# Dense masks applied on TensorE and gathered rows summed on VectorE in a 32-batch product-key tower

**Profile.** The page is one execution under the profiler, slowest core; times in us unless marked ns, Lnnn a source line. Parts: engine busy times, 40 slices in busy tenths (PEclk is TensorE's granted clock), DMA queues, the critical chain, the costliest instruction groups (busy, mean ns, idle before and its releaser), DMA issues.

```text
span 3967.4 us, 78590 instructions
## 1 busy us (share of the span) xinstructions
PE 3433.8 (87%) x23981; PEld 2643.6 (67%) x24363; DVE 3091.1 (78%) x14050; ACT 1911.7 (48%) x5255; POOL 2243.4 (57%) x2410
## 2 busy tenths in 40 slices
PE   5636999999999999999999999999999999999854
PEld 4524777776777776776777777777776777777743
DVE  5757788888888888888888888888888888887523
ACT  1014555555555555554555555555555555555410
POOL 0035766666666666666666666666666666666403
PEclk9999999999999999999999999999999999999955
DMA  4112444444444444444444444444444444444412
GB/s 113 40 27 80 134 118 118 119 118 114 116 115 113 120 119 122 124 117 118 117 117 117 113 115 114 119 119 121 125 116 119 117 118 115 114 115 127 115 24 38
DMA packets 250104, 430.62 MB, mean 109 GB/s; under 512 B 81977, under 2 KB 83172, under 8 KB 248992
## 3 DMA queue, kind: packets, MB, share of 16 engines
q1 hardware_dynamic: 181152, 289.10, 25.1%
q0 software_dynamic: 68608, 137.08, 14.1%
HBM read 421.15 MB, written 5.24 MB: 107 GB/s over the span
## 4 chain that ended last, share of the span: by engine, by line
PE 52%; DVE 31%; issue 6%; ACT 6%; POOL 2%; DMA 1%; DVEq 0%; SPq 0%; ACTq 0%; POOLq 0%
PE psD L1653 16%; PE psF L1646 12%; PE psH L1687 5%; DVE weight L950 5%; DVE topi L905 2%; PE psB L1463 2%; POOL mem L641 2%; DVE mem L940 2%; PE psE L1711 2%; DVE hot L887 1%; ACT diag L1357 1%; PE psF L1642 1%; ACT mem L1330 1%; DVE tail_y L688 1%; PE psB L1576 1%
## 5 line engine op out<-in xcount | busy, mean ns | idle before, releaser
L641 POOL DMA_INDIRECT mem<-in_kv_table,row_now x2048 | 2097.8, 1024 | 676.3 <-issue 598.9
L1653 PE MATMUL psD<-mem,weight 128*128 128x128 f32 x8192 | 1152.8, 284 | 127.8 <-DVE weight L950 72.8
L1653 PEld LDWEIGHTS psD<-mem,weight 128*128 128x128 f32 x8192 | 1024.9, 193 | 291.2 <-DVE weight L950 125.2
L1330 ACT ACTIVATE mem<-psF 128x512 f32<-128x512 f32 x1024 | 610.0, 596 | 1182.8 <-PE psF L1646 1176.7
L1646 PE MATMUL psF<-mem,pick 128*128 128x512 bf16 x3010 | 835.6, 384 | 26.3 <-ACT mem L1330 4.2
L1357 ACT ACTIVATE diag<-ident,w_now 128x128 f32<-128x128 f32 x2048 | 652.0, 395 | 1.5 <-DVE w_now L1042 1.4
L1687 PEld LDWEIGHTS psH<-diag,mem 128*128 128x128 f32 x4096 | 498.9, 192 | 41.5 <-issue 5.0
L1687 PE MATMUL psH<-diag,mem 128*128 128x128 f32 x4096 | 500.2, 275 | 4.1 <-DMA mem<-in_kv_table,row_now 4.1
L1646 PEld LDWEIGHTS psF<-mem,pick 128*128 128x128 bf16 x3072 | 298.7, 99 | 282.3 <-ACT mem L1330 29.5
L950 DVE SCALAR_TENSOR_TENSOR weight<-psF,mem 128x512 f32<-128x512 f32 x512 | 349.2, 682 | 121.3 <-ACT mem L1330 111.9
L609 POOL TENSOR_TENSOR tick_pool<-ones 128x1 f32<-128x1 f32 x188 | 38.4, 204 | 677.7 <-DVE row_now L1034 569.8
(11 more groups left out here) (385 smaller groups left out, 5254.6 us busy)
## 6 DMA issues: line engine op xcount, KB each, us to landing
mem<-in_kv_dense SPq DMA_DIRECT2D x1024, 256.0 KB
mem<-in_kv_table,row_now POOLq DMA_INDIRECT x2048
mem<-in_L_tok_leaf_ids SPq DMA_DIRECT2D x4, 2048.0 KB, 10.7
mem<-in_L_tok_op_ids SPq DMA_DIRECT2D x4, 896.0 KB, 10.0
slots_x<-hid SPq DMA_DIRECT2D x4, 320.0 KB, 3.9
ex_in<-slots_x SPq DMA_DIRECT2D x8, 160.0 KB, 2.8
slots_y<-mem SPq DMA_DIRECT2D x8, 160.0 KB, 2.2
mem<-in_L_ffn_w SPq DMA_DIRECT2D x16, 64.0 KB, 2.2
```

The source lines that it names most:

```text
L641: pool.indirect_dma_start(out=got[:, h, k, :], out_offset=None, in_=t["kv_table"], in_offset=bass.IndirectOffsetOnAxis(ap=row_now[:, q, c: ...
L1330: A.activation(expd[:, a % 2, :], score_bank, ACT.Exp).then_inc(exp_done, 1)
L1653: mm = T.matmul(psD[:, head(h)], weight[:, a % 2, head(h)], table[:, a % SLOTS_T, h, :], start=(a == 0 and h == 0), stop=(a == TILES - 1 a ...
```

**Timings so far.**

| what | value |
|---|---|
| time, median of 3 runs | 3967.78 us (3967.06 to 3973.16) |
| the profiled execution's own time | 3969.14 us |
| its span in the trace | 3967.4 us |
| TensorE busy (matmuls) | 3433.8 us, 87% |
| TensorE weight loads (overlap matmuls) | 2643.6 us, 67% |
| VectorE busy | 3091.1 us, 78% |
| ScalarE busy | 1911.7 us, 48% |
| GpSimd busy | 2243.4 us, 57% |
| mean granted clock of TensorE | 0.965 of full speed |

**Reference program.**

```python
NUM_KEYS = 64; NUM_KV = NUM_KEYS ** 2
q = (x @ Wq_pk).reshape(b, n, P, HEADS, DIM_KEY).transpose(2, 0, 1, 3, 4)
sim = jnp.einsum('pbnhd,pkhd->pbnhk', q, pk_keys)
scores, idx = jax.lax.top_k(sim, PK_TOPK)
idx0 = idx[0]
idx1 = idx[1] * NUM_KEYS
index = (idx0[..., :, None] + idx1[..., None, :]).reshape(b, n, HEADS, PK_TOPK * PK_TOPK)
score = (scores[0][..., :, None] + scores[1][..., None, :]).reshape(b, n, HEADS, PK_TOPK * PK_TOPK)
final_scores, pk_idx = jax.lax.top_k(score, FINAL_TOPK)
final_indices = jnp.take_along_axis(index, pk_idx, axis=-1)
final_scores = jax.nn.softmax(final_scores, axis=-1)
...
k = jnp.einsum('bnhk,bnhkd->bnhd', kv_scores, keys_table[ind])
v = jnp.einsum('bnhk,bnhkd->bnhd', kv_scores, values_table[ind])
```

**Patch.**

- Dense heads: ScalarE makes a penalty relu(17 - margin) of each margin tile, in bfloat16, in a ring of four; TensorE adds -16384 times it to the score in PSUM as a fourth product; ScalarE's exp then writes the weight itself, in a ring of four. VectorE's mask product is gone. Margins are expanded four tiles ahead and scores two, each in two banks.
- Gathered heads: VectorE sums the rows with their weights, 16 dependent steps a head on 128x128; ScalarE's diagonals and TensorE's products with them are gone. Four transposes then bring the sums to psE instead of psH.
- The products with `band` write 32 partitions instead of 128, alternating between two quads.
- All turns are set anew.

```diff
+RING = 4
+FORBID = -16384.0
...
-BAND = 2 * KEYS - KG
+BAND = 32 - KG
...
+QUAD = 32
...
-HN, Q, S, PEAK, SCALE, PT, ATT, EMBED, XT, SIM = 1, 2, 3, 5, 7, 7, 8, 9, 10, 11
-LISTS = (13, 15, 16, 17, 17, 19, 19, 19, 19, 19, 22, 23, 25, 25, 26, 27, 27, 28, 28, 31)
-CANDS = (0, 1, 2, 3, 6, 6, 6, 7, 7, 7, 7, 8, 8, 9, 10, 10, 11, 14, 14, 15, 16, 16, 16)
-WEIGHTS, COMMIT = 19, 21
-TRAITS, W_EXP = 6, 10
-SPREADS, HOTS, SUMS, MARGIN = (19, 20, 21), (20, 22, 24), (22, 24), 28
-S1, PEAK1, SCALE1, P1T, ATT1, Q1, LN1, HK, KVR = 12, 13, 15, 15, 16, 18, 17, 17, 19
-WKV, EXW, MIX_T, RO, LN2, H2, KK, SG, MERGE, XM, GATE = 21, 21, 22, 22, 24, 24, 27, 28, 30, 30, 31
-LOGITS, GATE_EXP, PICK, CUM, SLOT, KV_OUT, VAL = 0, 0, 2, 2, 4, 4, 6
-DIAGS = ((0, 2, 3), (5, 5, 7, 7), (11, 11, 12), (14, 15, 16, 16))
-MIXES = ((5, 6), (9, 13), (16, 17), (21, 22))
+HN, Q, S, PEAK, SCALE, PT, ATT, EMBED, XT, SIM = 0, 3, 4, 5, 6, 7, 8, 8, 10, 11
+LISTS = (13, 14, 18, 18, 18, 19, 19, 19, 19, 19, 22, 23, 23, 26, 26, 28, 28, 28, 29, 30)
+CANDS = (0, 1, 2, 2, 2, 3, 4, 5, 5, 5, 5, 7, 7, 7, 8, 8, 9, 11, 11, 12, 15, 16, 17)
+WEIGHTS, COMMIT = 17, 20
+TRAITS, W_EXP = 9, 11
+SPREADS, HOTS, SUMS, MARGIN = (19, 20, 22), (21, 22, 24), (24, 26), 26
+S1, PEAK1, SCALE1, P1T, ATT1, Q1, LN1, HK, KVR = 12, 12, 13, 15, 15, 18, 17, 18, 19
+WKV, EXW, MIX_T, RO, LN2, H2, KK, SG, MERGE, XM, GATE = 21, 21, 23, 25, 25, 26, 27, 28, 29, 30, 31
+LOGITS, GATE_EXP, PICK, CUM, SLOT, KV_OUT, VAL = 0, 0, 2, 2, 3, 4, 6
+MIXES = (0, 5, 8, 23)
+GOT_OUT = 3
...
-        expd = lend(P, 2, DH * P, lent=lent_dense)
-        weight = sb("weight", [P, 2, DH * P])
+        penalty = lend(P, RING, DH * P, dt=BF16, lent=lent_dense)
+        kv_got = early[:, 0:2 * GH * P].rearrange("p (q g d) -> p q g d", q=2, g=GH)
+        weight = sb("weight", [P, RING, DH * P])
...
-        wz_now = sb("wz_now", [P, DH])
+        wz_now = sb("wz_now", [P, 2, DH])
...
-        score_bank, margin_banks = psF[:, 0:512], (psF[:, 512:1024], psA[:, :])
+        score_banks, margin_banks = (psF[:, 0:512], psF[:, 512:1024]), (psA[:, :], psH[:, :])
...
+            st.inc(pool.memset(lowest[:, :], float(TOPK + 1)))
...
-                        pool.wait_ge(kv_psum, b * GH + (h + 1 - GH))
+                        pool.wait_ge(got_mixed, b * GH + (h + 1 - GH))
...
-            def dense(b):
-
-                for a in range(TILES):
-                    yield a
-                    dve.wait_ge(exp_done, b * TILES + (a + 1))
-                    V.scalar_tensor_tensor(weight[:, a % 2, :], margin_banks[a % 2], float(TOPK),
-                                           expd[:, a % 2, :], ALU.is_gt, ALU.mult).then_inc(weighed, 1)
-                    yield
+            def mix(b, q):
+
+                st = Steps(dve, dve_mix)
+                for g in range(GH):
+                    for k in range(TOPK):
+                        yield MIXES[g] + k // 2
+                        if k == 0:
+                            if g == 0:
+                                dve.wait_ge(w_now_ready, b + 1)
+                            dve.wait_ge(gathered[g], b * 256 + 256)
+                            if g == 0 and not (isinstance(b, int) and b < 2):
+                                dve.wait_ge(kv_gotT_psum, b - 1)
+                            i = V.tensor_scalar(kv_got[:, q, g, :], got[:, g, 0, :], w_now[:, g, 0:1], None, ALU.mult)
+                        else:
+                            st.settle()
+                            i = V.scalar_tensor_tensor(kv_got[:, q, g, :], got[:, g, k, :], w_now[:, g, k:k + 1], kv_got[:, q, g, :], ALU.mult, ALU.add)
+                        if k < TOPK - 1:
+                            st.inc(i)
+                            yield
+                        else:
+                            i.then_inc(got_mixed, 1)
+                st.restart()
...
-                    dve.wait_ge(kv_psum, b * GH - GH)
+                    dve.wait_ge(got_mixed, b * GH - GH)
...
-            def carry(b):
-                yield HN
+            def carry(b, q):
+
+                yield 0
                 if not (isinstance(b, int) and b == 0):
-                    dve.wait_ge(kv_tok_ready, b)
-                V.tensor_copy(wz_now[:, :], wz[:, 0:DH])
+                    dve.wait_ge(got_mixed, b * GH)
+                V.tensor_copy(wz_now[:, q, :], wz[:, 0:DH])
                 V.tensor_copy(w_now[:, :, :], w_next[:, DH:H, :]).then_inc(w_now_ready, 1)
...
-                stages = [dense(b)]
+                stages = [mix(b, q)]
...
-                weave(*stages, carry(b))
+                weave(carry(b, q), *stages)
...
+            A.activation(forbid_b[:, :], ident[:, :], ACT.Copy, scale=FORBID)
...
+            def mark_tile(b, a):
+
+                act.wait_ge(mark_psum, b * TILES + (a + 1))
+                if a > RING - 1 or not (isinstance(b, int) and b == 0):
+                    act.wait_ge(tile_psum, b * TILES + (a + 1 - RING))
+                A.activation(penalty[:, a % RING, :], margin_banks[a % 2], ACT.Relu, scale=-1.0, bias=lowest[:, :]).then_inc(marked, 1)
+
             def exp_tile(b, a):
+
                 act.wait_ge(tile_psum, b * TILES + (a + 1))
-                A.activation(expd[:, a % 2, :], score_bank, ACT.Exp).then_inc(exp_done, 1)
+                if a > RING - 1 or not (isinstance(b, int) and b == 0):
+                    act.wait_ge(tile_mixed, b * TILES + (a + 1 - RING))
+                A.activation(weight[:, a % RING, :], score_banks[a % 2], ACT.Exp).then_inc(weighed, 1)
             def dense(b, last=False):
-                for a in range(2, TILES if last else TILES + 2):
-                    yield a - 2
-                    exp_tile(b, a)
-
-            def finish(b):
+                for a in range(TILES):
+                    yield a
+                    if a + 2 < TILES:
+                        exp_tile(b, a + 2)
+                    elif not last:
+                        exp_tile(b + 1, a + 2 - TILES)
+                    yield
+                    if a + 4 < TILES:
+                        mark_tile(b, a + 4)
+                    elif not last:
+                        mark_tile(b + 1, a + 4 - TILES)
+
+            def finish(b, q):
                 act.wait_ge(tile_mixed, b * TILES + TILES)
                 act.wait_ge(w_now_ready, b + 1)
                 for h in range(DH):
-                    i = A.activation(kv_tok[:, h, :], psD[:, h * P:(h + 1) * P], ACT.Copy, scale=wz_now[:, h:h + 1])
+                    i = A.activation(kv_tok[:, h, :], psD[:, h * P:(h + 1) * P], ACT.Copy, scale=wz_now[:, q, h:h + 1])
                 i.then_inc(kv_tok_ready, 1)
                 yield KV_OUT
                 act.wait_ge(kv_tokT_psum, b + 1)
                 copy(kvT[:, 0:DH, :], psE[:, :].rearrange("p (h t) -> p h t", t=P), kv_ready)
-            def mix(b):
-                for g in range(GH):
-                    for k in range(TOPK):
-                        yield DIAGS[g][k * len(DIAGS[g]) // TOPK]
-                        if k == 0:
-                            if g == 0:
-                                act.wait_ge(w_now_ready, b + 1)
-                            if g >= 2:
-                                act.wait_ge(kv_psum, b * GH + (g - 1))
-                        i = A.activation(diag[:, g % 2, k, :], ident[:, :], ACT.Copy, scale=w_now[:, g, k:k + 1])
-                    i.then_inc(diag_ready, 1)
-                yield MIXES[GH - 1][1] + 1
-                act.wait_ge(kv_psum, b * GH + GH)
-                copy(kvT[:, DH:H, :], psH[:, :].rearrange("p (h t) -> p h t", t=P), kv_ready)
+            def out_got(b):
+                yield GOT_OUT
+                act.wait_ge(kv_gotT_psum, b + 1)
+                copy(kvT[:, DH:H, :], psE[:, :].rearrange("p (h t) -> p h t", t=P), kv_ready)
...
+            mark_tile(0, 0)
+            mark_tile(0, 1)
             exp_tile(0, 0)
+            mark_tile(0, 2)
             exp_tile(0, 1)
+            mark_tile(0, 3)
...
-                stages = [finish(b - 1)] if not isinstance(b, int) or b > 0 else []
-                stages += [dense(b, last), mix(b)]
+                stages = [finish(b - 1, 1 - q)] if not isinstance(b, int) or b > 0 else []
+                stages += [dense(b, last)]
+                if not isinstance(b, int) or b > 0:
+                    stages += [out_got(b - 1)]
...
-                    for g in range(GROUPS):
-                        first = BAND - (c * KEYS + g * KG)
-                        mm = T.matmul(psB[:, 0:512], band[c][:, first:first + P], key_hot[:, g, :],
-                                      start=(c == 0 and g == 0), stop=(c == 1 and g == GROUPS - 1))
+                    for k in range(GROUPS):
+                        g = k // 2 + (k % 2) * GROUPS // 2
+                        row = c * KEYS + g * KG
+                        quad, first = row - row % QUAD, BAND - row % QUAD
+                        mm = T.matmul(psB[quad:quad + QUAD, 0:512], band[c][:, first:first + QUAD], key_hot[:, g, :],
```

(112 more changed lines are left out.)

**Outcome.** Change in run time: -7.4%.

The changed kernel took 3676.39 us (median of four executions, 3670.39 to 3680.0), against 3967.42 us before on the same chip: a ratio of 0.926, 95% interval 0.925 to 0.928. The profiled execution took 3675.39 us, its span is 3673.7 us.

The account below looks back on a forecast made before the run. VectorE, in its order, was to end last: 89 us of work plus about 11 of idle, a batch of about 99.5 us; 8.5 us saved over 31 batches, 265 us, gave 3703 us. Expected 3705 us, between 3600 and 3820.

Parts of the forecast that it names:

- narrow band products: On TensorE, band products alternating between two output quads may overlap; eight took 1.89 us, so up to 2 us saved.
- The sum: Per batch: TensorE 90 to 93 us plus 3, VectorE 89 plus about 11, GpSimd 91; VectorE ends last, about 99.5 us.
- 11 of its 17 us of idle: On VectorE, about 11 of 17 us of idle a batch stay, kept by its other chains.
- TensorE less 7 to 10 us of work a batch: TensorE's net: diagonal products go (15.6 us), penalty products add 7 us, transposes 1 us, band products save up to 2 us.
- VectorE's 64 steps at about 0.29 us, with 2 us between them: VectorE's gathered sums: 64 operations of about 0.29 us, 19 us, plus some 2 us of settling between them.
- VectorE out of the chain from the dense tiles' exp to their weights: VectorE leaves the exp-to-weights chain, so its waits there, 4.8 us a batch, go, and TensorE's for weights too.
- The 4.8 us of the forecast: VectorE's waits in the chain from exp to weights, 4.8 us a batch, forecast to go.
- ScalarE trades 21 us of diagonals for 32 relus of 0.6 us: On ScalarE, 21 us of diagonals are replaced by 32 relus of 0.6 us each.
- A floor of 91 us a batch by GpSimd's gathers: GpSimd waited 160 of 1000 us for rows, so it needs 91 us a batch: a floor close by.
- The prediction's strongest way to a slower kernel: VectorE stands 10 us a batch at a late gathered head, holding the tail and next rows: 4010 us; slower 0.06.

**Why the prediction was right, and what it did not see.**

**Main cause.** The kernel went from 3967 to 3676 us because a batch went from 108.2 to 98.9 us. TensorE was the fullest engine, busy 100.1 us a batch. It lost the gathered sums, gained the penalty product and now works 91.4 us. VectorE gave its mask product away for the sums, an even trade, 90.4 to 88.1 us, and now ends last. With half of VectorE's sums left out the kernel took 3554 us; with TensorE's penalty product left out it took 3673 us, no change. So VectorE's order sets the time now. TensorE's products between VectorE's steps are still 27% of the chain that ended last, and their speed counts, as the narrow band products below show. The gain needed both the new division of work and the new turns: the division at the turns of before took 4045 us, and the turns with the division of before 4660 us.

**What the exchange does to the work.** Each half was run alone, in one execution. With the mask alone moved to TensorE the kernel took 4036 us, with TensorE busy 105 us a batch. With the sums alone moved to VectorE it took 4298 us, with VectorE busy 107 us a batch. Only together does neither engine rise. The times of these two do not show that each half loses, since they ran at the turns of before, where the whole exchange lost as well. Their busy times say more. The whole exchange kept VectorE busy 88 us and TensorE 91 us a batch at the new turns, and 89 and 95 us at the old ones, so these hang on turns by up to 3 us. That leaves each half at most 1 to 3 us under the old batch of 108.2 us at the turns where it was timed. That no placement makes one half pay is argued from this; neither half was run at other turns.

**And it needs the turns.** The prediction gave the new turns no term. With all the changed work at the turns of before the kernel took 4045 us, 1.8% slower than before, and with the new turns on the old work 4660 us. So neither the exchange nor the placement gives the gain; the pair does. The exchange lowers what the engines must do, and the placement decides how much they stand: at old turns TensorE waited 5.9 us a batch for the tail's norm on VectorE and 4.9 us for two more results of its tail, and VectorE stood 2.9 and 2.3 us for TensorE and ScalarE. The sum came out because it assumed, with no reason given, that VectorE would keep 11 of its 17 us of idle. It kept 98.9 - 88.1 = 10.8 us, but the runs show that this was the work of the placement, not a property of the chains: at old turns VectorE was idle 22 us a batch. So that step was right in size by luck. Which tuple does it stays open: among the new turns, the sums put back to their old turns cost 139 us; among the old turns, the sums put to their new ones gave 39 us.

**Term by term.**

- The prediction's sum has small slips. VectorE's 91 us less 22 plus 19 plus 2 is 90, not 89; with 11 us of idle that is 101, not 99.5; and 31 times 8.5 us is 264, not 265. By its own terms the forecast would have been about 3750 us, further from the measured 3676 us. VectorE's work measured 88.1 us a batch.
- TensorE less 7 to 10 us of work a batch: measured 8.7, of which some work now runs at the lower clock.
- VectorE's 64 steps at about 0.29 us, with 2 us between them, 20.6 us a batch: about right in what they cost, though not in how long one lasts. A scalar_tensor_tensor on 128x128 takes 0.347 us, so the 64 steps come to 22 us; the estimate was taken from another operation, a tensor_tensor product of that size at 273 ns. But records on VectorE overlap, and busy time counts an overlap once (lines below). One step starts 0.07 us before the operation ahead of it ends. Four steps in a row, each waiting for the last, take 1.50 us and start 0.38 us apart. With 32 of the 64 steps left out, VectorE's busy time fell by 9.9 us a batch, 0.31 us for each. The Trainium skill (VectorE: DVE Perf Modes, The TRN2 errata) has (N + 151) / 0.96 ns for an add of two fp32 tensors, as an estimate 291 ns at N = 128; the trace has 273 ns for the product before (L1030) and 292 ns for the same one after (L1049), and the 347 ns of the scalar_tensor_tensor is longer.
- VectorE out of the chain from the dense tiles' exp to their weights: right. TensorE waited 20.5 us in 1000 for weights before and 5.4 after, and VectorE no longer waits for that exp, which had cost it 3.8 us a batch (35.4 us in 1000). The 4.8 us of the forecast were all of its idle before the mask products.
- ScalarE trades 21 us of diagonals for 32 relus of 0.6 us: they take 0.69 us, 22 us a batch. It hardly matters: ScalarE has 4% of the chain that ended last.
- A floor of 91 us a batch by GpSimd's gathers: close by, as said. With half of VectorE's sums left out, GpSimd waited for rows only 15 us in 1000, at a batch of 94.2 us.
- The prediction's strongest way to a slower kernel, VectorE standing 10 us a batch at a gathered head that lands late: did not come. The first steps of the four heads' sums waited 0.2 us a batch for their weights and nothing for a gather.

Records of VectorE behind the third point, from the changed kernel:

```profile
1600.51 0.28 DVE L1118 TENSOR_TENSOR ysr<-num,kvr 64x128 f32<-64x128 f32 x1
1600.72 0.34 DVE L965 SCALAR_TENSOR_TENSOR early<-mem,w_now,early 128x128 f32<-128x128 f32 x1
...
1609.46 1.50 DVE L965 SCALAR_TENSOR_TENSOR early<-mem,w_now,early 128x128 f32<-128x128 f32 x4
```

**Narrow band products.** The prediction had them save up to 2 us of TensorE. They did shorten: eight take 1.04 us instead of 1.89, twice a batch, and with a record of 0.38 us each they start about 0.09 us apart instead of 0.22. The Trainium skill (TensorEngine Tiling (Array Packing), Key Properties) says that different tiles of the array can run matmuls in parallel; the trace agrees, by those numbers. But the same kernel with 128-wide products took 3645 us, 31 us less; the ratios to before are 0.918 (0.916 to 0.919) and 0.926 (0.925 to 0.928). TensorE then waits for VectorE's norm of the tail in any case, and the shorter products only lengthen that wait, in one batch from 0.36 to 1.97 us. In the same stretch the granted clock fell, to 0.77 on average over 6.2 us, and three score products behind it took 1.49 us instead of 0.81, at 1.2 GHz. The Trainium skill (TensorE: Matmul & The Clock Gate, What's actually happening) has a gate that lowers the clock by how busy the array has been; the trace agrees so far as the fall comes with the wait. Waits are enough without narrow products: with the sums alone moved to VectorE, and with the new turns on the old work, the band products were 128 wide, TensorE waited 100 and 156 us in 1000 for weights, and the granted clock was 0.92 and 0.93. And narrow products are not enough without the wait: with half of VectorE's sums left out, TensorE waited 0.77 us behind the narrow products of a batch and the clock stayed at 1.00. So the fall here goes with the longer wait; whether the narrower use of the array has a share in it stays open.

**What to carry to other kernels.**

Before moving work off a full engine, count what each engine has afterwards: here each half of the exchange made one engine fuller, 105 and 107 us of a batch of 108.2 us, and only the two together lowered the fullest one. Where engines run woven stages in order, a division of work and its placement are one change: try the new division with its own placement, and do not judge either with the other's. Work saved just ahead of a wait for another engine gained nothing here, and on TensorE it cost granted clock.

**What the hardware showed that was not expected.**

- Less TensorE work made the kernel slower: 3676 us with narrow band products, 3645 us with wide ones, and a granted clock over the span of 0.947 against 0.960.
- A chain of 128x128 scalar_tensor_tensor operations on VectorE, each waiting for the last, starts one each 0.38 us: 0.347 us of operation and 0.03 to 0.04 us of hand-over.
- ScalarE's relu with a bias from memory and bfloat16 output took 0.69 us on 128x512 (L1354), where its exp of the same size took 0.61 (L1361).
